# A four-layer graph network on one core: edge records kept in SBUF, last writes inside the rounds, rounds unrolled, new timetables

## Chip, core and metric

One core of a Trainium2 chip. The metric is the device time of one execution, in microseconds, as the median of several runs.

## What is computed

There are 100,000 nodes of 128 features and 25,000 directed edges (src uniform, dst sorted and denser at low numbers). Four layers follow each other; each normalizes x, applies a ReLU and adds a message-passing update to x.

```python
def reference(x, src, dst, edge_attr_2, edge_weight, ...):      # cut
    h = relu(layernorm(x));  x = x + L0(h)   # gcn: w = deg^-1/2[src] * weight * deg^-1/2[dst], 0 where src == dst
                                             # out = segment_sum(w * h[dst], src) + h / deg
    h = relu(layernorm(x));  x = x + L1(h)   # two sage convs: relu(mean over dst of h[src] @ Wl.T + b + h @ Wr.T), twice
    h = relu(layernorm(x));  x = x + L2(h)   # msg = relu([h[src], h[dst], edge_attr] @ mW1 + mb1) @ mW2 + mb2
                                             # upd = relu([h, mean over dst of msg] @ uW1 + ub1) @ uW2 + ub2 + h
                                             # out = layernorm(upd) * gamma + beta
    h = relu(layernorm(x));  x = x + L3(h)   # relu(h @ Wself.T + bself + (mean over src of h[dst] @ Wn.T + bn, 0 if none))
    return x
```

## The kernel before

Only nodes that an edge touches need the sums; the kernel works on 50 chunks of 512 edges (128 partitions x 4), with five chunk streams per round and ten rounds per stage, and it gathers and adds rows of tables in HBM (`node`, `sums`) with indirect DMAs that GpSimd (POOL) issues. All nodes also go through the layers as if they had no edge, in 18 dense streams of 512 rows spread over the stages (`SLOTS`); rows of nodes with edges are overwritten at the end. The stages are setup, gcn, sage1, sage2, mlp, mean and final, with a barrier of all engines between them. Inside a stage every engine runs its steps in a fixed order that a table (`TIMES`: a period and a time for every step, in units of 10 ns) gives; `rounds` emits the first and last rounds straight and the middle ones as a loop. Per chunk, the indices (`gidx`), leader indices (`aidx`, `lead`) and an edge record (`rec`) come from tables in HBM each time. The final stage writes the rows of dst nodes to the output in its rounds, keeps the rows of src nodes in HBM (`outs`, with their indices in `leadw`), and writes these in a tail behind the rounds, chunk after chunk.

Of the kernel before, what the change touches and what calls it, by code (L numbers as in the profile page):

```python
# [11 lines left out]
P = 128  # L12
# [26 lines left out]
SLOTS = {"gcn": range(0, 5), "sage1": range(5, 8), "sage2": range(8, 13), "mlp": range(13, 15), "mean": range(15, 18)}  # L39
# [3 lines left out]
def slot_base(m):  # L43
# [5 lines left out]
    "gcn": (8977, (  # L49
# [25 lines left out]
    )),  # L75
# [21 lines left out]
    )),  # L97
# [105 lines left out]
class Plan:  # L203
# [28 lines left out]
    def holder(self, s, name, i):  # L232
# [4 lines left out]
        while isinstance(j, int) and not 0 <= j < (RD if ps < G else ND):  # L237
            if j < -self.late - 2:
                return None
# [2030 lines left out]
```

## Time and profile before

| what | us |
|---|---|
| median of 3 runs (6038.02 to 6101.95) | 6042.21 |
| the profiled execution | 6062.23 |
| its span | 6060.5 |
| busy: PE, DVE, ACT, POOL | 4124.2, 4012.5, 3436.3, 3914.4 |

The profile gives the busy time of each engine, the granted TensorE clock as a share of full speed, the busy share of the DMA engines, and groups of instructions by line and tile, with what ended the idle time in front of them. "Issue" is time in which an engine waited for nothing that the profile shows.

### The profile page before, as it was taken

To read this page: it belongs to the slowest core of one execution; us is meant where nothing else is said; L and a number is where in the kernel's file an instruction comes from. 1 tells how busy PE (TensorE), PEld (TensorE's weight loads), DVE (VectorE), ACT (ScalarE), POOL (GpSimd) and SP (SyncE) were. 2 spreads that over 40 slices of the span, in tenths; PEclk is the share of its full clock that TensorE was granted. 3 is DMA by queue.
4 is the path that set the end of the run, shared out by engine and by line. 5 is a ranking of instruction groups with operands and counts; after the bars stand their busy time and mean duration, and the time that the engine had idled before them with its cause. 6 is when DMAs were issued, how large, how long until landed. Compare 5 with 4: busy or idle time off the path is not lost. (4 is left out here: it accounts for less than half of the span.)

```text
span 6060.5 us, 99225 instructions
## 1 busy us (share of the span) xinstructions
PE 4124.2 (68%) x24164; PEld 3260.4 (54%) x24164; DVE 4012.5 (66%) x19253; ACT 3436.3 (57%) x8552; POOL 3914.4 (65%) x3277
## 2 busy tenths in 40 slices
PE   4647666675766667888876888887798885666300
PEld 3435555553545445776755666665677774555300
DVE  4658776775977775767766766676688895666300
ACT  0026665665766665777765666666688884444200
POOL 5757777763666654666646777774577766666455
PEclk8768777786877788999987998999899997777655
DMA  9937878885787775777756766765455554666321
GB/s 232 317 87 170 199 177 197 190 208 132 169 198 186 188 164 151 191 183 191 191 114 181 197 189 171 189 183 117 118 130 133 130 119 121 173 168 179 99 75 61
DMA packets 1228052, 995.47 MB, mean 164 GB/s; under 512 B 307192, under 2 KB 962661, under 8 KB 1227571
## 3 DMA queue, kind: packets, MB, share of 16 engines
q1 hardware_dynamic: 470376, 481.55, 26.3%
q0 software_dynamic: 224000, 238.18, 22.7%
q10 hardware_dynamic: 533260, 271.51, 16.5%
q14 instruction: 314, 2.56, 0.1%
q8 instruction: 102, 1.67, 0.1%
HBM read 432.86 MB, written 561.75 MB: 164 GB/s over the span
## 5 line engine op out<-in xcount | busy, mean ns | idle before, releaser
L1074 POOL DMA_INDIRECT node<-sage_comb,sage_aidx x400 | 657.0, 1642 | 430.6 <-issue 345.9
L1074 POOL DMA_INDIRECT sums<-mean_comb,mean_aidx x200 | 333.3, 1667 | 157.4 <-issue 109.5
L1074 POOL DMA_INDIRECT node<-gcn_comb,gcn_aidx x200 | 329.4, 1647 | 161.0 <-issue 140.6
L1074 POOL DMA_INDIRECT sums<-mlp_comb,mlp_aidx x200 | 327.9, 1640 | 148.2 <-issue 107.9
L369 PE MATMUL sage_p<-ident,sage_dh 128*128 128x128 f32 x1056 | 182.0, 306 | 286.2 <-ACT sage_dh L363 268.1
L2030 POOL DMA_INDIRECT out<-final_last_rows,final_last_index x200 | 196.8, 984 | 189.2 <-DMA out<-final_last_rows,final_last_index 106.0
L376 PE MATMUL sage_p<-wT,sage_dhT 128*128 128x128 f32 x1408 | 288.5, 332 | 41.8 <-ACT sage_dhT L945 24.0
L369 PEld LDWEIGHTS sage_p<-ident,sage_dh 128*128 128x128 f32 x1056 | 130.7, 155 | 341.4 <-ACT sage_dh L363 301.9
L363 ACT ACTIVATE sage_dh<-sage_dx,sage_dn_shift,sage_dn_rstd 128x128 f32<-128x128 f32 x704 | 286.7, 482 | 31.6 <-DVE sage_dn_shift L352 28.5
L494 POOL DMA_INDIRECT mlp_a<-node,mlp_gidx x200 | 201.9, 1010 | 146.7 <-issue 55.1
L376 PEld LDWEIGHTS sage_p<-wT,sage_dhT 128*128 128x128 f32 x1408 | 244.1, 216 | 82.3 <-ACT sage_dhT L948 36.2
L494 POOL DMA_INDIRECT sage_agg<-node,sage_gidx x200 | 207.1, 1036 | 123.1 <-issue 57.4
L494 POOL DMA_INDIRECT sage_a<-node,sage_gidx x200 | 205.0, 1025 | 125.7 <-issue 98.0
L494 POOL DMA_INDIRECT mean_s<-sums,mean_gidx x200 | 206.1, 1030 | 113.4 <-issue 68.8
L494 POOL DMA_INDIRECT final_s<-sums,final_gidx x200 | 200.9, 1005 | 120.3 <-issue 47.2
L494 POOL DMA_INDIRECT xs<-in_x,idx x200 | 212.7, 1064 | 88.0 <-issue 47.4
L759 PE MATMUL hist<-lo,hi 128*126 128x400 f16 x800 | 195.2, 420 | 102.3 <-DVE lo L713 98.4
L2030 POOL DMA_INDIRECT out<-final_od,final_lead x200 | 209.1, 1045 | 77.0 <-issue 71.6
L380 PE MATMUL sage_p<-brow,ones 128*128 128x128 bf16 x1056 | 248.4, 235 | 0.0
L494 POOL DMA_INDIRECT gcn_sm<-small,gcn_gidx x200 | 203.1, 1015 | 61.0 <-issue 59.5
L494 POOL DMA_INDIRECT mlp_w<-node,mlp_gidx x200 | 202.9, 1014 | 61.0 <-issue 56.4
L494 POOL DMA_INDIRECT gcn_x<-in_x,gcn_gidx x200 | 198.7, 993 | 60.9 <-issue 60.9
(348 smaller groups left out, 15855.5 us busy)
## 6 DMA issues: line engine op xcount, KB each, us to landing
node<-b ACTq DMA_DIRECT2D x100, 1024.0 KB
sums<-zero_row ACTq DMA_DIRECT2D x100, 1024.0 KB
node<-zero_row ACTq DMA_DIRECT2D x50, 1152.0 KB
sage_krow<-key_rows SPq DMA_DIRECT2D x100, 256.0 KB
sage_dx<-in_x SPq DMA_DIRECT2D x88, 256.0 KB
out<-sage_dy SPq DMA_DIRECT2D x88, 256.0 KB, 3.2
gcn_dx<-in_x SPq DMA_DIRECT2D x55, 256.0 KB
out<-gcn_dy SPq DMA_DIRECT2D x55, 256.0 KB, 2.6
```

The lines of the kernel that those rows point to most:

```text
L363: tiles(lambda t: nc.scalar.activation(out[:, t, :], x[:, t, :], func, bias=b.sh[:, t:t + 1], scale=b.rs[:, t:t + 1])).then_inc(done, 1)
L369: return tiles(lambda t: nc.tensor.transpose(ps[:, t * P:(t + 1) * P], x[:, t, :], ident))
L376: last = nc.tensor.matmul(o, xT[:, t * P:(t + 1) * P], w, start=True, stop=plus is None and bias is None)
L380: last = nc.tensor.matmul(o, bias[0], bias[1], start=False, stop=True)
L494: pool.indirect_dma_start(out, None, table, bass.IndirectOffsetOnAxis(ap=idx[:, t:t + 1], axis=0), element_offset=offset).then_inc(signal, 16)
L759: last = nc.tensor.matmul(hist[0:HIGH, n, b, 0:LOW], hi[c][:, n * T + t, b * HIGH:(b + 1) * HIGH], lo[c][:, n * T + t, :], start=False, st ...
L1074: pool.indirect_dma_start(table, bass.IndirectOffsetOnAxis(ap=e.aidx[c][:, t:t + 1], axis=0), e.comb[c][:, t, :], None, element_offset=off ...
L2030: pool.indirect_dma_start(table, bass.IndirectOffsetOnAxis(ap=idx[:, first + t:first + t + 1], axis=0), rows[:, t, :], None, bounds_check= ...
```

## The change

Indices, records and leader indices live in SBUF for the whole program (`k.gidx`, `k.rec`, `k.leads`, `k.leadd`); their loads and stores and the tables for them go. All loops are unrolled (`rounds`, and those of setup), and the extra semaphore ticks with them. In the final stage dst rows of nodes that are also a src are dropped (index pushed past N where DISD > 0), src rows are written in the rounds (`write_s`), in a chain of their own beside that of `write_d`, and the gathered sums have two buffers; the tail goes. `mlp` puts its combined rows into the tile of matches. The zero fills of `sums` go by halves of each partition's run of rows (`fill_half`) in place of column halves, in pieces of 512 bytes. All timetables are new, and one dense stream moves from sage2 to gcn.

```diff
-SLOTS = {"gcn": range(0, 5), "sage1": range(5, 8), "sage2": range(8, 13), ...
+SLOTS = {"gcn": range(0, 6), "sage1": range(6, 9), "sage2": range(9, 13), ...
...
-    "gcn": (8977, (
+    "gcn": (8877, (
...
-    "sage1": (6308, (
+    "sage1": (6708, (
...
-    "sage2": (6832, (
+    "sage2": (6746, (
...
-    "mlp": (8959, (
+    "mlp": (9000, (
...
-    "mean": (6396, (
+    "mean": (6895, (
...
-    "final": (5141, (
+    "final": (7700, (
...
-def rounds(step, eng, plan):
...
-    for k in range(late + 1):
-        one_round(k)
-    with eng.Fori(late + 1, RD - 1) as k:
-        one_round(k)
-    for k in range(RD - 1, ND + late):
-        one_round(k)
+def rounds(step, plan):
+    for k in range(ND + plan.late):
+        for _, late, s, name in plan.items:
+            if 0 <= k - late < (RD if s < G else ND):
+                step(name, k - late, s)
...
+        self.gidx = sb("gidx", [P, NCH, 2 * T], I32)
+        self.rec = sb("rec", [P, NCH, RF], F32)
+        self.leads = sb("leads", [P, NCH, T], I32)
+        self.leadd = sb("leadd", [P, NCH, T], I32)
...
+def fill_half(eng, table, k, half, filled, c):
+    w = ZR * D
+    to = table.rearrange("(c p z) f -> c p (z f)", p=P, z=ZR)[c][:, half * w:(half + 1) * w]
+    eng.dma_start(to.rearrange("p (n f) -> p n f", f=D),
+                  k.zero[:, 0:D].unsqueeze(1).to_broadcast([P, ZR, D])).then_inc(filled, 16)
...
-                    fill(act, tb.sums, 0, D, k.zero[:, 0:D], e.filled, i * G + c)
+                    fill_half(act, tb.sums, k, 0, e.filled, i * G + c)
...
-                if name == "get_index" and not is_last(i):
-                    wait_alone(sp, e.ticks, e.gathered[c], (i + 1) * T * 16)
-                    load_index(sp, e, tb, i + 1, c)
...
-                    load_records(sp, e, tb, 1, i + 1, c)
+                    load_keys(sp, e, tb, 1, i + 1, c)
...
-                   Node("put_out", SYNC, 900, after=(("out", 0, 0),), main=False),
-                   Node("get_side", SYNC, 900, after=(("out", 0, 0),), main=False),
-                   Node("get_keys", SYNC, 2250, after=(("out", 0, 0), ("put_out", 0, 0), ("write_d", 0, 0)), main=False)])
+                    Node("write_s", GPSIMD, 2 * FETCH, after=(("out", 0, 0),), main=False, adds="src"),
+                    Node("get_side", SYNC, 900, after=(("out", 0, 0),), main=False)])
...
+                if name == "write_s":
+                    pool.wait_ge(e.done[c], at.after(i, "out"))
+                    write(name, y[c], rows_s[c], i, c)
+                if name == "fetch0" and not is_last(i) and i > 0:
+                    pool.wait_ge(e.done[c], at.after(i - 1, "mix3"))
...
-            write_last(0)
-            with pool.Fori(1, RD) as i:
-                write_last(i)
-            for c in L:
-                pool.wait_ge(last_written[c], RD * T * 16)
```

## Rows read from the trace of the kernel before

**Rows 1.** Busy time of the engines in four stretches: setup, gcn, final rounds, tail.

```profile
core 0: us, PE busy (x) PEld busy (x) DVE busy (x) ACT busy (x) POOL busy (x), PEclk, DMA share, GB/s
0.00:383.00 383.00, 198.31 (x814) 140.37 (x814) 208.65 (x883) 2.15 (x2) 232.28 (x271) 0.79 0.94 235
383.00:1440.00 1057.00, 715.88 (x4100) 570.56 (x4100) 759.11 (x4025) 655.28 (x1675) 733.82 (x605) 0.79 0.76 180
5060.00:5696.00 636.00, 411.20 (x2300) 325.58 (x2300) 393.61 (x1700) 272.83 (x650) 408.98 (x399) 0.78 0.60 163
5696.00:6060.00 364.00, 0.00 (x0) 0.00 (x0) 0.00 (x0) 0.00 (x0) 196.80 (x200) 0.50 0.23 71
```

**Rows 2.** Groups of the final stage's indirect writes on POOL, then one wait.

```profile
L2030 POOL DMA_INDIRECT out<-final_od,final_lead x200 | 209.1, 1045 | 77.0 <-issue 71.6 <-PE final_p L369 3.4 <-PE final_p L380 0.9
...
L2030 POOL DMA_INDIRECT out<-final_last_rows,final_last_index x200 | 196.8, 984 | 189.2 <-DMA out<-final_last_rows,final_last_index 106.0 <-issue 47.4 <-DMA final_last_rows<-out_src 35.8
...
POOL out L2030 <- DMA out<-final_last_rows,final_last_index: 106.0, 49, 2.2
```

**Rows 3.** Waits: total us, times, longest us; last row within 5150 to 6060 us.

```profile
POOL sage_agg L494 <- DMA sage_gidx<-gather_index: 44.5, 3, 43.9
POOL mlp_a L494 <- DMA mlp_gidx<-gather_index: 44.3, 1, 44.3
...
POOL sage_a L494 <- DMA sage_gidx<-gather_index: 27.3, 4, 23.3
...
POOL mean_s L494 <- DMA mean_gidx<-gather_index: 16.5, 2, 16.2
...
DVE final_junk L2195 <- DMA final_rec<-records: 77.6, 28, 5.4
```

More of the change, by code:

```diff
@@ L38 @@
 ND = RD + 1
-SLOTS = {"gcn": range(0, 5), "sage1": range(5, 8), "sage2": range(8, 13), "mlp": range(13, 15), "mean": range(15, 18)}
+SLOTS = {"gcn": range(0, 6), "sage1": range(6, 9), "sage2": range(9, 13), "mlp": range(13, 15), "mean": range(15, 18)}
 BLOCKS = 18
@@ L195, with __init__ @@
 class Node:
-    def __init__(self, name, eng, length, after=(), main=True, take=None, give=None, adds=False):
+    def __init__(self, name, eng, length, after=(), main=True, take=None, give=None, adds=None):
         self.name, self.eng, self.length, self.after, self.main = name, eng, length, after, main
@@ L217, in __init__ @@
         self.before = {}
-        for kind in ["table"] + sorted({n.take for n in node.values() if n.take is not None}):
-            if kind == "table":
-                takes = [(slot, late, s, name, name) for slot, late, s, name in self.items if node[s, name].adds]
+        chains = sorted({n.adds for n in node.values() if n.adds})
+        for kind in chains + sorted({n.take for n in node.values() if n.take is not None}):
+            if kind in chains:
+                takes = [(slot, late, s, name, name) for slot, late, s, name in self.items if node[s, name].adds == kind]
             else:
@@ L232, in holder @@
     def holder(self, s, name, i):
-        ps, ptake, gives, back = self.before[s, name]
-        j = i - back if back else i
-        while isinstance(j, int) and not 0 <= j < (RD if ps < G else ND):
-            if j < -self.late - 2:
-                return None
-            ps, ptake, gives, back = self.before[ps, ptake]
-            j = j - back
-        return ps, gives, j
+        while True:
+            s, name, gives, back = self.before[s, name]
+            i = i - back
+            if 0 <= i < (RD if s < G else ND):
+                return s, gives, i
+            if i < -self.late - 2:
+                return None
 def make_plan(streams, phase):
@@ L250, in make_plan @@
     return Plan(streams, period, when)
-def rounds(step, eng, plan):
-    late = plan.late
-    def one_round(k):
-        for _, l, s, name in plan.items:
-            if not isinstance(k, int) or 0 <= k - l < (RD if s < G else ND):
-                step(name, k - l if l else k, s)
-    for k in range(late + 1):
-        one_round(k)
-    with eng.Fori(late + 1, RD - 1) as k:
-        one_round(k)
-    for k in range(RD - 1, ND + late):
-        one_round(k)
+def rounds(step, plan):
[3 more added lines that the diff above has]
+                step(name, k - late, s)
 def tiles(f):
@@ L344, in norm_vector @@
     if name == pre + "mean_var":
-        wait_alone(dve, b.ticks, done, at.before(i, name))
+        dve.wait_ge(done, at.before(i, name))
         tiles(lambda t: nc.vector.bn_aggr(b.mv[:, t, :], b.st[:, t, :])).then_inc(done, 1)
@@ L423, in chunk_rows @@
 def chunk_rows(table, i, c):
-    return table[DynSlice(i * G + c, 1)].rearrange("c p f -> p c f")
+    return table[i * G + c]
 class Tables:
@@ L547, in setup_phase @@
         counted = [sem(f"counted{c}") for c in range(S)]
-        idx_set = [sem(f"idx_set{c}") for c in range(G)]
         gathered = [sem(f"gathered{c}") for c in range(G)]
@@ L602, in _ @@
             sp.dma_start(rec[:, :, EA:EA + 2 * T], tb.ea.rearrange("(c p t) k -> p c (t k)", p=P, t=T)).then_inc(rec_in, 16)
-            sp.wait_ge(index_in, 32)
-            sp.dma_start(tb.gidx.rearrange("c p k -> p c k"), gidx[:, :, :]).then_inc(recs_out, 16)
-            with sp.Fori(0, RD) as i:
+            for i in range(RD):
                 for c in range(G):
                     sp.wait_ge(gathered[c], (i + 1) * T * 16)
-                    sp.dma_start(chunk_rows(tb.xs, i, c), flat(xs[c][:, :, :]).unsqueeze(1)).then_inc(kept[c], 16)
+                    sp.dma_start(chunk_rows(tb.xs, i, c), flat(xs[c][:, :, :])).then_inc(kept[c], 16)
             sp.wait_ge(rows_set, 1)
@@ L660, in _ @@
             act.wait_ge(zero_set, 3)
-            with act.Fori(0, NCH) as c:
-                fill(act, tb.node, 0, W1, k.zero[:, :], filled, c)
+            for c in range(NCH):
+                fill_rows(act, tb.node, 0, W1, k.zero[:, 0:W1], filled, c)
             act.wait_ge(split_out, 1)
@@ L701, in _ @@
             assert links[0] == LINKS
-            with dve.Fori(0, NCH // S) as i:
+            for i in range(NCH // S):
                 for c in range(S):
-                    dve.wait_ge(led[c], at.before(i, "pick"))
-                    dve.wait_ge(counted[c], i + 1)
-                    nc.vector.tensor_copy(part[c][:, :].unsqueeze(1), parts[:, DynSlice(i * S + c, 1), :]).then_inc(led[c], 1)
-                for c in range(S):
-                    dve.wait_ge(led[c], at.before(i, "onehots"))
+                    if i > 0:
+                        dve.wait_ge(counted[c], i)
                     for n in range(2):
                         for t in range(T):
-                            a = 2 * n * T + t
-                            nc.vector.tensor_scalar(hi[c][:, n * T + t, :], iota[:, 0:2 * HIGH], part[c][:, a:a + 1], None, ALU.is_equal)
-                            last = nc.vector.tensor_scalar(lo[c][:, n * T + t, :], iota[:, :], part[c][:, a + T:a + T + 1],
-                                                           None, ALU.is_equal)
+                            part = parts[:, i * S + c, 2 * n * T + t:2 * n * T + t + T + 1]
+                            nc.vector.tensor_scalar(hi[c][:, n * T + t, :], iota[:, 0:2 * HIGH], part[:, 0:1], None, ALU.is_equal)
+                            last = nc.vector.tensor_scalar(lo[c][:, n * T + t, :], iota[:, :], part[:, T:T + 1], None, ALU.is_equal)
                     last.then_inc(led[c], 1)
-            for c in range(S):
-                dve.wait_ge(led[c], at.before(NCH // S, "pick"))
             dve.wait_ge(turned, 1)
@@ L752, in _ @@
                                      skip_group_check=True)
-            with pe.Fori(0, NCH // S) as i:
+            for i in range(NCH // S):
                 for c in range(S):
-                    pe.wait_ge(led[c], at.after(i, "onehots"))
+                    pe.wait_ge(led[c], i + 1)
                     for n in range(2):
@@ L989, in __init__ @@
         self.p = [banks[c % len(banks)] for c in L]
-        self.gidx = [sb(f"gidx{c}", [P, 2 * T], I32) for c in L]
-        self.aidx = [sb(f"aidx{c}", [P, T], I32) for c in L]
-        self.rec = [sb(f"rec{c}", [P, RF], F32) for c in L]
         self.krow = [sb(f"krow{c}", [P, CH], F32) for c in L]
         self.same = [sb(f"same{c}", [P, T, HALF], F32) for c in L]
-        self.comb = [sb(f"comb{c}", [P, T, width], F32) for c in L]
-        self.b = [Norm(sb, f"n{c}", k.ticks) for c in L]
+        if width is None:
+            self.comb = [x[:, 0:U, :].rearrange("p u (v f) -> p (u v) f", f=D) for x in self.same]
+        else:
+            self.comb = [sb(f"comb{c}", [P, T, width], F32) for c in L]
+        self.b = [Norm(sb, f"n{c}") for c in L]
         self.done = [sem(f"done{c}") for c in L]
-        self.gidx_in = [sem(f"gidx_in{c}") for c in L]
-        self.aidx_in = [sem(f"aidx_in{c}") for c in L]
-        self.rec_in = [sem(f"rec_in{c}") for c in L]
+        self.krow_in = [sem(f"krow_in{c}") for c in L]
         self.side_in = [sem(f"side_in{c}") for c in L]
@@ L1081, in edge_tail, with fetch_nodes @@
             + [Node("keep", SCALAR, 600, after=(("add1", 1, 0),), give=bank),
-               Node("add0", GPSIMD, ADD, after=(("keep", 0, 0),) + leads, main=False, adds=True),
-               Node("add1", GPSIMD, ADD, after=(("add0", 0, 200),), main=False, adds=True)])
-def fetch_nodes(pairs, free):
-    return [Node(f"fetch{n}", GPSIMD, FETCH, after=((free, 0, 0), ("get_index", 0, 0)) if n == 0 else ((f"fetch{n - 1}", 0, -2300),), main=False)
+               Node("add0", GPSIMD, ADD, after=(("keep", 0, 0),), main=False, adds="table"),
+               Node("add1", GPSIMD, ADD, after=(("add0", 0, 200),), main=False, adds="table")])
+def fetch_nodes(pairs, free, back=0):
+    return [Node(f"fetch{n}", GPSIMD, FETCH, after=((free, back, 0),) if n == 0 else ((f"fetch{n - 1}", 0, -2300),), main=False)
             for n in range(pairs)]
@@ L1131, in gcn_phase @@
         dis2 = [sb(f"dis2{c}", [P, T], F32) for c in L]
-        ends = [sb(f"ends{c}", [P, 2, T], F32) for c in L]
         dup = [sb(f"dup{c}", [P, T], F32) for c in L]
@@ L1185, in step @@
                     pool.wait_ge(e.done[c], at.after(i, "y"))
-                    wait_alone(pool, e.ticks, e.gidx_in[c], (i + 2) * 16)
                 if name.startswith("fetch") and not is_last(i):
-                    pair(int(name[5:]), c)
+                    pair(int(name[5:]), i + 1, c)
                 if name in ("add0", "add1"):
-                    add_pair(pool, e, plan, tb.node, name, i, c, 0)
+                    add_pair(pool, e, plan, tb.node, k.leads, name, i, c, 0)
             for c in L:
-                wait_alone(pool, e.ticks, e.gidx_in[c], 16)
                 for n in range(4):
-                    pair(n, c)
-            rounds(step, pool, plan)
+                    pair(n, 0, c)
+            rounds(step, plan)
             for c in L:
@@ L1218, in step @@
                                                                    in1=x[c][:, t, :], op0=ALU.mult, op1=ALU.add)).then_inc(e.done[c], 1)
-                leaders_vector(nc, dve, k, e, name, i, c, KS, SKS, e.comb[c][:, :, D], dup[c])
+                leaders_vector(nc, dve, k, e, name, i, c, KS, SKS, e.comb[c][:, :, D], dup[c], k.leads)
                 if name == "match":
-                    match_keys(nc, dve, e, i, c, KS, w[c])
+                    match_keys(nc, dve, k, e, i, c, KS, w[c])
             start_streams(dve, e, dn)
             dve.wait_ge(blank, G)
-            rounds(step, dve, plan)
+            rounds(step, plan)
         @block.scalar
@@ L1233, in step @@
                 if name == "fill":
-                    fill(act, tb.node, W1, W2, k.b12[:, 0, :], e.filled, i * G + c)
-                    fill(act, tb.node, W2, WT, k.b12[:, 1, :], e.filled, i * G + c)
+                    fill_rows(act, tb.node, W1, W2, k.b12[:, 0:D], e.filled, i * G + c)
+                    fill_rows(act, tb.node, W2, WT, k.b12[:, D:2 * D], e.filled, i * G + c)
                 edge_scalar_tail(nc, act, e, name, i, c, e.comb[c][:, :, 0:D])
-            rounds(step, act, plan)
+            rounds(step, plan)
             act.wait_ge(e.filled, NCH * 32)
@@ L1249, in step @@
                     combine_rows(nc, e.p[c], e.same[c], h[c]).then_inc(e.done[c], 1)
-            rounds(step, pe, plan)
+            rounds(step, plan)
 def sage1_phase(nc, k, tb, inp, out):
@@ L1282, in sage1_phase @@
         sumT = [sb(f"sumT{c}", [P, CH], F32) for c in L]
-        inv = [sb(f"inv{c}", [P, T], F32) for c in L]
         dis = [sb(f"dis{c}", [P, T], F32) for c in L]
@@ L1339, in step @@
                     pool.wait_ge(e.done[c], at.after(i, "x1"))
-                    wait_alone(pool, e.ticks, e.gidx_in[c], (i + 2) * 16)
                 if name.startswith("fetch") and not is_last(i):
-                    pair(int(name[5:]), c)
+                    pair(int(name[5:]), i + 1, c)
                 if name in ("add0", "add1"):
-                    add_pair(pool, e, plan, tb.node, name, i, c, W1)
+                    add_pair(pool, e, plan, tb.node, k.leadd, name, i, c, W1)
             for c in L:
-                wait_alone(pool, e.ticks, e.gidx_in[c], 16)
                 for n in range(2):
-                    pair(n, c)
-            rounds(step, pool, plan)
+                    pair(n, 0, c)
+            rounds(step, plan)
             for c in L:
@@ L1376, in step @@
                 norm_vector(nc, dve, e.done[c], at, i, "h_", name, e.b[c], x1[c])
-                leaders_vector(nc, dve, k, e, name, i, c, KD, SKD, count[c], dup[c])
+                leaders_vector(nc, dve, k, e, name, i, c, KD, SKD, count[c], dup[c], k.leadd)
                 if name == "match":
-                    match_keys(nc, dve, e, i, c, KD, e.rec[c][:, INVD:INVD + T])
+                    match_keys(nc, dve, k, e, i, c, KD, field(k, i, c, INVD))
             start_streams(dve, e, dn)
-            rounds(step, dve, plan)
+            rounds(step, plan)
         @block.scalar
@@ L1401, in step @@
                 edge_scalar_tail(nc, act, e, name, i, c, e.comb[c][:, :, :])
-            rounds(step, act, plan)
+            rounds(step, plan)
             act.wait_ge(e.filled, NCH * 16)
@@ L1416, in step @@
                     apply_columns(nc, e.p[c], sumT[c], k.wT[:, 0, :]).then_inc(e.done[c], 1)
-            rounds(step, pe, plan)
+            rounds(step, plan)
 def sage2_phase(nc, k, tb, inp, out):
@@ L1495, in step @@
                     pool.wait_ge(e.done[c], at.after(i, "mix"))
-                    wait_alone(pool, e.ticks, e.gidx_in[c], (i + 2) * 16)
                 if name.startswith("fetch") and not is_last(i):
-                    pair(int(name[5:]), c)
-                if name == "add0":
-                    wait_alone(pool, e.ticks, e.aidx_in[c], (i + 1) * 16)
+                    pair(int(name[5:]), i + 1, c)
                 if name in ("add0", "add1"):
-                    add_pair(pool, e, plan, tb.node, name, i, c, W2)
+                    add_pair(pool, e, plan, tb.node, k.leadd, name, i, c, W2)
             for c in L:
-                wait_alone(pool, e.ticks, e.gidx_in[c], 16)
                 for n in range(2):
-                    pair(n, c)
-            rounds(step, pool, plan)
+                    pair(n, 0, c)
+            rounds(step, plan)
             for c in L:
@@ L1523, in _ @@
             start_streams(dve, e, dn)
-            rounds(step, dve, plan)
+            rounds(step, plan)
         @block.scalar
@@ L1539, in step @@
                 if name == "fill":
-                    fill(act, tb.sums, D, 2 * D, k.zero[:, 0:D], e.filled, i * G + c)
+                    fill_half(act, tb.sums, k, 1, e.filled, i * G + c)
                 edge_scalar_tail(nc, act, e, name, i, c, e.comb[c][:, :, :])
-            rounds(step, act, plan)
+            rounds(step, plan)
             act.wait_ge(e.filled, NCH * 16)
@@ L1564, in step @@
                     apply_columns(nc, e.p[c], hT[c], k.wT[:, 2, :]).then_inc(e.done[c], 1)
-            rounds(step, pe, plan)
+            rounds(step, plan)
 def mlp_phase(nc, k, tb, inp, out):
@@ L1673, in _ @@
                 dense_sync(sp, dn, inp, out, "first", 0, d)
-            rounds(step, sp, plan)
+            rounds(step, plan)
             for c in L:
@@ L1694, in step @@
                     pool.wait_ge(e.done[c], at.after(i, "plus_d"))
-                    wait_alone(pool, e.ticks, e.gidx_in[c], (i + 2) * 16)
                 if name.startswith("fetch") and not is_last(i):
-                    pair(int(name[5:]), c)
-                if name == "add0":
-                    wait_alone(pool, e.ticks, e.aidx_in[c], (i + 1) * 16)
+                    pair(int(name[5:]), i + 1, c)
                 if name in ("add0", "add1"):
-                    add_pair(pool, e, plan, tb.sums, name, i, c, 0)
+                    add_pair(pool, e, plan, tb.sums, k.leadd, name, i, c, 0)
             for c in L:
-                wait_alone(pool, e.ticks, e.gidx_in[c], 16)
                 for n in range(4):
-                    pair(n, c)
-            rounds(step, pool, plan)
+                    pair(n, 0, c)
+            rounds(step, plan)
             for c in L:
@@ L1757, in _ @@
             start_streams(dve, e, dn)
-            rounds(step, dve, plan)
+            rounds(step, plan)
         @block.scalar
@@ L1780, in step @@
                 edge_scalar_tail(nc, act, e, name, i, c, e.comb[c][:, :, :])
-            rounds(step, act, plan)
+            rounds(step, plan)
         @block.tensor
@@ L1823, in step, with update_nodes @@
                     apply_columns(nc, p, col[c], k.wD[:, 4, :]).then_inc(done, 1)
-            rounds(step, pe, plan)
-UPDATE = ([Node("turn_u", TENSOR, 440, after=(("get_side", 1, 0),)), Node("uhT", SCALAR, 590),
-           Node("mix_u", TENSOR, 1350, after=(("fetch1", 1, 0),))]
-          + [Node("relu_u", SCALAR, 680), Node("mix_u2", TENSOR, 1540), Node("res", VECTOR, 690, after=(("put_out", 1, 0),))]
-          + ln("t_")
-          + [Node("gamma", VECTOR, 690), Node("beta", VECTOR, 690), Node("addx", VECTOR, 690)]
-          + ln("h3_")
-          + [Node("turn3", TENSOR, 440), Node("h3T", SCALAR, 590)])
+            rounds(step, plan)
+def update_nodes(kept):
+    return ([Node("turn_u", TENSOR, 440, after=(("get_side", 1, 0),)), Node("uhT", SCALAR, 590),
+             Node("mix_u", TENSOR, 1350, after=(("fetch1", 1, 0),))]
+            + [Node("relu_u", SCALAR, 680), Node("mix_u2", TENSOR, 1540), Node("res", VECTOR, 690, after=((kept, 1, 0),))]
+            + ln("t_")
+            + [Node("gamma", VECTOR, 690), Node("beta", VECTOR, 690), Node("addx", VECTOR, 690)]
+            + ln("h3_")
+            + [Node("turn3", TENSOR, 440), Node("h3T", SCALAR, 590)])
 def update_vector(nc, dve, k, e, name, i, c, x2, h2, y):
@@ L1959, in step @@
                     pool.wait_ge(e.done[c], at.after(i, "mix_u"))
-                    wait_alone(pool, e.ticks, e.gidx_in[c], (i + 2) * 16)
                 if name.startswith("fetch") and not is_last(i):
-                    pair(int(name[5:]), c)
-                if name == "add0":
-                    wait_alone(pool, e.ticks, e.aidx_in[c], (i + 1) * 16)
+                    pair(int(name[5:]), i + 1, c)
                 if name in ("add0", "add1"):
-                    add_pair(pool, e, plan, tb.sums, name, i, c, D)
+                    add_pair(pool, e, plan, tb.sums, k.leads, name, i, c, D)
             for c in L:
-                wait_alone(pool, e.ticks, e.gidx_in[c], 16)
                 for n in range(2):
-                    pair(n, c)
-            rounds(step, pool, plan)
+                    pair(n, 0, c)
+            rounds(step, plan)
             for c in L:
@@ L1989, in step @@
                 if name == "match":
-                    match_keys(nc, dve, e, i, c, KS, e.rec[c][:, INVS:INVS + T])
+                    match_keys(nc, dve, k, e, i, c, KS, field(k, i, c, INVS))
             start_streams(dve, e, dn)
-            rounds(step, dve, plan)
+            rounds(step, plan)
         @block.scalar
@@ L2004, in step @@
                 edge_scalar_tail(nc, act, e, name, i, c, e.comb[c][:, :, :])
-            rounds(step, act, plan)
+            rounds(step, plan)
         @block.tensor
@@ L2022, in step, with write_chunk, __init__ @@
                     apply_columns(nc, e.p[c], hT[c], k.wT[:, 5, :]).then_inc(e.done[c], 1)
-            rounds(step, pe, plan)
-def write_chunk(pool, table, rows, idx, first, signal):
+            rounds(step, plan)
+def write_chunk(pool, table, rows, idx, signal):
     for t in range(T):
-        pool.indirect_dma_start(table, bass.IndirectOffsetOnAxis(ap=idx[:, first + t:first + t + 1], axis=0), rows[:, t, :], None,
+        pool.indirect_dma_start(table, bass.IndirectOffsetOnAxis(ap=idx[:, t:t + 1], axis=0), rows[:, t, :], None,
                                 bounds_check=N - 1, oob_is_err=False).then_inc(signal, 16)
 class FinalSide:
-    def __init__(self, sb, sem, k, nodes, banks):
+    def __init__(self, sb, sem, nodes, banks):
         L = range(G)
         self.nodes, self.at, self.p = nodes, Counter(main_steps(nodes[0])), banks
-        self.gidx = [sb(f"gidx{c}", [P, 2 * T], I32) for c in L]
-        self.b = [Norm(sb, f"n{c}", k.ticks) for c in L]
+        self.b = [Norm(sb, f"n{c}") for c in L]
         self.done = [sem(f"done{c}") for c in L]
-        self.gidx_in = [sem(f"gidx_in{c}") for c in L]
         self.side_in = [sem(f"side_in{c}") for c in L]
-        self.gathered = [sem(f"gathered{c}") for c in L]
-        self.ticks = sem("ticks")
+        self.gathered = [[sem(f"gathered{c}_{b}") for b in range(2)] for c in L]
 def final_phase(nc, k, tb, out):
@@ L2072, in final_phase @@
         x2, h2, y, h3, od = (each(n, [P, T, D]) for n in ("x2", "h2", "y", "h3", "od"))
-        s34 = each("s34", [P, T, 2 * D])
+        s34 = [[sb(f"s34{c}_{b}", [P, T, 2 * D], F32) for b in range(2)] for c in L]
         hT, uT = each("hT", [P, CH]), each("uT", [P, CH])
-        rec = each("rec", [P, RF])
         krow = [sb(f"krow{c}", [P, 2, HALF], F32) for c in L]
-        lead = [sb(f"lead{c}", [P, 2, T], I32) for c in L]
         junk = [sb(f"junk{c}", [P, 2 * U, HALF], BF16) for c in L]
         seen = each("seen", [P, 2, U])
+        skip = each("skip", [P, T])
+        rows_d = [sb(f"rows_d{c}", [P, T], I32) for c in L]
+        rows_s = [sb(f"rows_s{c}", [P, T], I32) for c in L]
         ones = sb("ones", [P, HALF], BF16)
@@ new lines, in load_side, with load_first, load_out @@
+                sp.dma_start(flat(h2[c][:, :, :]), chunk_rows(tb.h2s, i, c)).then_inc(e.side_in[c], 16)
+            def load_first(i, c):
+                for n in range(2):
+                    sp.dma_start(krow[c][:, n, :], key_row(tb, 1 - n, i, c)[:, 0:HALF]).then_inc(keys_in[c], 16)
+            def load_out(i, c):
+                sp.dma_start(flat(od[c][:, :, :]), chunk_rows(tb.outd, i, c)).then_inc(out_in[c], 16)
+            def step(name, i, c):
+                if name == "get_out" and i > 0:
+                    sp.wait_ge(written["write_d"][c], i * T * 16)
+                    load_out(i, c)
+                if name == "get_keys" and not is_last(i):
+                    sp.wait_ge(e.done[c], at.after(i, "uniq"))
+                    load_first(i + 1, c)
@@ L2129, in _ @@
             for c in L:
-                load_index(sp, e, tb, 0, c)
                 load_side(0, c)
-                load_keys(0, c)
-            rounds(step, sp, plan)
-            for c in L:
-                sp.wait_ge(kept[c], RD * 32 + 1)
-            for c in L:
-                load_last(0, c)
-            with sp.Fori(1, RD) as i:
-                for c in L:
-                    wait_alone(sp, e.ticks, last_written[c], i * T * 16)
-                    load_last(i, c)
+                load_first(0, c)
@@ L2143, in _, with pair, write @@
+                load_out(0, c)
+            rounds(step, plan)
         @block.gpsimd
         def _(pool):
-            def pair(n, c):
+            def pair(n, i, c):
                 for t in (2 * n, 2 * n + 1):
-                    gather(pool, s34[c][:, t, :], tb.sums, e.gidx[c], t, e.gathered[c])
+                    gather(pool, s34[c][i % 2][:, t, :], tb.sums, k.gidx[:, i * G + c, t:t + 1], e.gathered[c][i % 2])
+            def write(name, rows, idx, i, c):
+                held = plan.holder(c, name, i)
+                if held is not None:
+                    prior, _, j = held
+                    pool.wait_ge(written[name][prior], (j + 1) * T * 16)
+                write_chunk(pool, out, rows, idx, written[name][c])
@@ L2149, in step @@
             def step(name, i, c):
                 if name == "write_d":
-                    pool.wait_ge(e.done[c], at.after(i, "widx"))
-                    held = plan.holder(c, name, i)
-                    if held is not None:
-                        pool.wait_ge(written[held[0]], (held[2] + 1) * T * 16)
-                    wait_alone(pool, e.ticks, out_in[c], (i + 1) * 16)
-                    write_chunk(pool, out, od[c], lead[c][:, 0, :], 0, written[c])
-                if name == "fetch0" and not is_last(i):
-                    pool.wait_ge(e.done[c], at.after(i, "mix3"))
-                    wait_alone(pool, e.ticks, e.gidx_in[c], (i + 2) * 16)
+                    pool.wait_ge(e.done[c], at.after(i, "rows"))
@@ L2160, in step @@
+                    pool.wait_ge(out_in[c], (i + 1) * 16)
+                    write(name, od[c], rows_d[c], i, c)
+                if name == "write_s":
[3 more added lines that the diff above has]
+                    pool.wait_ge(e.done[c], at.after(i - 1, "mix3"))
                 if name.startswith("fetch") and not is_last(i):
-                    pair(int(name[5:]), c)
+                    pair(int(name[5:]), i + 1, c)
@@ L2163, in _ @@
             nc.gpsimd.memset(ones[:, :], 1.0).then_inc(ones_set, 1)
             for c in L:
-                wait_alone(pool, e.ticks, e.gidx_in[c], 16)
                 for n in range(2):
-                    pair(n, c)
-            rounds(step, pool, plan)
+                    pair(n, 0, c)
+            rounds(step, plan)
             for c in L:
-                pool.wait_ge(written[c], RD * T * 16)
-            def write_last(i):
-                for c in L:
-                    if c > 0:
-                        pool.wait_ge(last_written[c - 1], (i + 1) * T * 16)
-                    elif not isinstance(i, int):
-                        pool.wait_ge(last_written[G - 1], i * T * 16)
-                    wait_alone(pool, e.ticks, last_in[c], (i + 1) * 32)
-                    write_chunk(pool, out, last_rows[c], last_index[c], 0, last_written[c])
@@ L2181, in _ @@
-            write_last(0)
-            with pool.Fori(1, RD) as i:
-                write_last(i)
-            for c in L:
-                pool.wait_ge(last_written[c], RD * T * 16)
+                pool.wait_ge(written["write_d"][c], RD * T * 16)
+                pool.wait_ge(written["write_s"][c], RD * T * 16)
         @block.vector
@@ L2210, in step @@
                                                    op0=ALU.max, op1=ALU.add).then_inc(e.done[c], 1)
-            start(dve, *e.done, *kept)
+            start(dve, *e.done)
             dve.wait_ge(ones_set, 1)
-            rounds(step, dve, plan)
+            rounds(step, plan)
         @block.scalar
@@ L2218, in step @@
                 update_scalar(nc, act, k, e, name, i, c, hT[c], uT[c], h3[c], y[c])
-            rounds(step, act, plan)
+            rounds(step, plan)
         @block.tensor
@@ L2223, in step @@
             def step(name, i, c):
-                update_tensor(nc, pe, k, e, name, i, c, h2[c], lambda t: s34[c][:, t, 0:D], h3[c], hT[c], uT[c])
+                s = s34[c][i % 2]
+                update_tensor(nc, pe, k, e, name, i, c, h2[c], lambda t: s[:, t, 0:D], h3[c], hT[c], uT[c],
+                              (e.gathered[c][i % 2], (i // 2 + 1) * T * 16))
                 if name == "mix3":
                     pe.wait_ge(e.done[c], at.before(i, name))
-                    rows_matmul(nc, e.p[c], hT[c], k.wT[:, 4, :], (k.ident[:, :], lambda t: s34[c][:, t, D:2 * D]),
+                    rows_matmul(nc, e.p[c], hT[c], k.wT[:, 4, :], (k.ident[:, :], lambda t: s[:, t, D:2 * D]),
                                 (k.ones[:, :], k.brow[:, 3, :])).then_inc(e.done[c], 1)
-            rounds(step, pe, plan)
+            rounds(step, plan)
 def gnn_program(nc, inp, out):
```

436 lines of the change are left out of this document (173 added, 263 removed), and 264 rows, old and new, of the table TIMES.

## The prediction

> Two places carry the change: the final stage with its tail, and the round order of the other stages.
>
> The tail of 364 us runs nothing but 200 indirect writes; PE, DVE and ACT are idle in it [rows 1]. A write takes 0.98 us, but each chunk of four waits for the one before it to land, 49 waits of 2.2 us, so the 50 chunks take about 7 us each [rows 2]. The change moves these writes into the final rounds. There POOL had 400 descriptors and was busy 409 of 636 us [rows 1]; with 600 it becomes the bound. At 1.03 us and 0.3 us of issue each [rows 2], 600 take about 800 us, and filling and draining the rounds adds 40 to 60. The final stage, 1000 us from 5060 to the end [rows 1], should so last about 850: 150 us less. The waits that end with the record load (77.6 us of DVE) and the index stores behind them go [rows 3], so nothing else should hold these rounds longer than POOL.
>
> Setup (383 us) loses the index copies on POOL, the picks on DVE and the loop edges: I estimate 20 us. The edge stages lose the index loads that their first gathers waited for, 44.5, 44.3, 27.3 and 16.5 us in total, most of it one wait per stage [rows 3]; much of such a wait is the turn between stages, so I count 20 to 30 us. Against that, the new timetables plan longer rounds for some stages (sage1 63.1 to 67.1 us, mean 64.0 to 69.0) and a sixth dense stream in gcn, whose rounds are already thick (DVE busy 759 of 1057 us [rows 1]). I let this eat 10 to 20 us. The fills move the same bytes in pieces of the same size and should change nothing.
>
> Sum: 6042 - 150 - 20 - 10 = about 5860 us.
>
> The strongest way to the other side: the order of work is fixed, so if the new tables put late additions and stores into the rounds and each of the five stages really runs 5 us longer per round, 50 rounds cost 250 us, which eats the whole gain: about 6110 us.
>
> I expect 5860 us, between 5690 and 6010, with chances of 0.82 faster, 0.09 the same and 0.09 slower.

## The result: slightly slower, and the profile after

The changed kernel took 6101.51 us (median of 31 runs, 6053.81 to 6128.65) beside 6055.85 us for the kernel before (31 runs); the ratio is 1.0059, with a 95% interval of 1.0042 to 1.0076. The profiled execution has a span of 6106.3 us, against 6060.5.

The barriers between the stages stand in both traces, so the difference of 46 us can be put down to stages. The lengths in us, from barrier to barrier:

| stage | before | after | difference |
|---|---|---|---|
| setup, with the small table | 383 | 357 | -27 |
| gcn | 1056 | 1288 | +232 |
| sage1 | 865 | 847 | -18 |
| sage2 | 886 | 857 | -29 |
| mlp | 1061 | 1009 | -51 |
| mean | 805 | 841 | +36 |
| final, with the tail before | 1004 | 907 | -97 |

The same views as before, of the kernel after. First the engines' busy time in setup, gcn and final (us, busy us and count of each engine, granted clock, DMA share, GB/s), which answers to [rows 1]:

```profile
0.00:356.00 356.00, 150.33 (x814) 107.83 (x814) 195.72 (x833) 2.15 (x2) 243.26 (x221) 0.81 0.96 250
357.00:1644.00 1287.00, 845.50 (x4760) 643.06 (x4760) 867.82 (x4520) 775.20 (x1950) 727.07 (x605) 0.78 0.62 151
5199.00:6106.00 907.00, 456.93 (x2300) 362.62 (x2300) 403.97 (x1900) 270.74 (x650) 604.50 (x601) 0.68 0.36 110
```

In gcn the sixth stream adds 109 us of DVE and 120 of ACT, but the stage grew by 232, and every engine is busy for a smaller share than before: DVE 867.82 of 1287 us against 759.11 of 1057. Some engine stands still for longer than before.

The indirect writes of the final stage, by groups ([rows 2] before):

```profile
L1929 POOL DMA_INDIRECT out<-final_y,final_rows_s x200 | 204.0, 1020 | 142.5 <-DVE final_y L2082 83.0 <-issue 52.7 <-DMA out<-final_y,final_rows_s 5.0
...
L1929 POOL DMA_INDIRECT out<-final_od,final_rows_d x200 | 201.8, 1009 | 71.0 <-issue 57.3 <-DVE final_rows_d L2076 7.9 <-DVE final_n_mean_var L331 2.1
```

The tail is gone: the wait for the chunk before fell from 106.0 us to 5.0. A new wait of 83.0 us came, for the rows that the stage itself computes (`final_y`).

The waits of the first gathers and of `final_junk` ([rows 3] before; total us, times, longest):

```profile
POOL sage_agg L484 <- POOLq L780: 100.5, 1, 100.5
...
POOL mlp_a L484 <- POOLq L780: 24.4, 1, 24.4
POOL mean_s L484 <- POOLq L780: 23.1, 1, 23.1
...
DVE final_junk L2059 <- DMA final_krow<-key_rows: 13.2, 2, 10.9
```

With the index loads gone, the first gathers wait for the barrier itself, so nearly all of the old wait was POOL idle while the other engines finished the stage. In the traces the first gather of sage1, sage2, mlp and mean starts 0.7 to 0.8 us behind the barrier, where it started 2.5 to 4.4 us behind it; all four together that is 9 us. Ahead of sage1 POOL idles for longer than before (100.5 against 44.5 us): behind its last add of gcn the changed kernel runs only dense streams, for 100 us. The wait of DVE for the record load fell from 77.6 to 13.2 us.

Last, what ScalarE and GpSimd waited for in gcn, by the waits of the kernel after (total us, times, longest):

```profile
ACT gcn_dhT L919 <- issue: 78.1, 9, 10.9
ACT gcn_dy L348 <- issue: 65.2, 11, 7.6
...
POOL node L1038 <- ACT gcn_comb L1061: 196.5, 22, 21.9
POOL node L1038 <- DMA node<-gcn_comb,leads: 76.2, 25, 6.3
```

The longest waits of the same kinds in the kernel before:

```profile
ACT gcn_dhT L951 <- issue: 39.7, 10, 4.8
ACT gcn_dn_std L360 <- issue: 39.0, 9, 6.3
...
POOL node L1074 <- issue: 140.6, 195, 7.3
POOL node L1074 <- DMA node<-gcn_comb,gcn_aidx: 20.4, 5, 4.9
```

There POOL never waited for the rows that ScalarE combines (`gcn_comb`). All of ScalarE's idle time in gcn that is put down to an issue adds up to 120 us before and 194 after.

And the DMAs of the table fills by their tile (issue time in ns: minimum, median, maximum; then first and last start):

```profile
L471 ACTq DMA_DIRECT2D node<-b x100: 520/2922/6771, 410.5 to 1607.6; - x100
```

The same line of the kernel before:

```profile
L489 ACTq DMA_DIRECT2D node<-b x100: 541/1207/7372, 479.7 to 1428.4; - x100
```

The fills are the `node<-b` DMAs, 1 MB each, two per chunk, issued by ScalarE. Their issue took 190 us of gcn before and 266 after, summed over the 100 instructions; a part of it ran beside ScalarE's own steps. A piece of the timeline of the changed kernel shows why (start us, length us, engine, line; in brackets the idle time before):

```profile
737.91 0.52 ACTq L471 DMA_DIRECT2D node<-b  x1
...
738.47 2.63 ACTq L471 DMA_DIRECT2D node<-b  x1
...
741.22 4.00 ACTq L471 DMA_DIRECT2D node<-b  x1
...
745.25 5.39 ACTq L471 DMA_DIRECT2D node<-b  x1
750.68 0.69 ACT L919 ACTIVATE gcn_dhT<-gcn_p,bcol 128x512 f32<-128x512 f32 x1 [8.57 <-issue]
...
758.24 0.52 ACTq L471 DMA_DIRECT2D node<-b  x1
...
758.79 4.02 ACTq L471 DMA_DIRECT2D node<-b  x1
```

The first fill here is issued in 0.5 us; those close behind it take 2.6, 4.0, then 5.4 us, and ScalarE's next step waits until they are issued (8.57 us of idle time before the step at 750.68). In the new order of gcn the fills of four of the five chunks stand at 4.2, 7.0, 14.9 and 16.4 us of the planned round of 88.8 us; before they stood at 0.9, 24, 34, 69 and 80 us of 89.8.

### The profile page after: what moved, and what is told of

Read it like the earlier page. It is cut to its first block and busy times, and to the rows that moved or that the text cites. A ratio compares the mean times of both kernels' runs of the same rounds, so it can differ in the third digit from the quotient of the medians.

```text
span 6106.3 us, 85299 instructions
## 1 busy us (share of the span) xinstructions
PE 4169.4 (68%) x24252; PEld 3248.0 (53%) x24252; DVE 4050.2 (66%) x19392; ACT 3465.4 (57%) x8552; POOL 3903.4 (64%) x3227
## 5 line engine op out<-in xcount | busy, mean ns | idle before, releaser
L1038 POOL DMA_INDIRECT node<-sage_comb,leadd x400 | 650.6, 1626 | 453.4 <-DMA node<-sage_comb,leadd 311.8
L1038 POOL DMA_INDIRECT node<-gcn_comb,leads x200 | 326.2, 1631 | 325.3 <-ACT gcn_comb L1061 196.5
L1038 POOL DMA_INDIRECT sums<-mean_comb,leads x200 | 331.3, 1657 | 164.8 <-DMA sums<-mean_comb,leads 98.4
L1038 POOL DMA_INDIRECT sums<-mlp_same,leadd x200 | 325.1, 1626 | 120.8 <-issue 61.4
L484 POOL DMA_INDIRECT sage_agg<-node,gidx x200 | 206.8, 1034 | 190.7 <-POOLq L780 100.5
L361 PE MATMUL gcn_p<-wT,gcn_dhT 128*128 128x128 f32 x1056 | 223.6, 341 | 131.1 <-ACT gcn_dhT L913 74.3
L348 ACT ACTIVATE sage_dh<-sage_dx,sage_dn_shift,sage_dn_rstd 128x128 f32<-128x128 f32 x616 | 253.0, 482 | 88.8 <-DVE sage_dn_shift L337 88.2
L1929 POOL DMA_INDIRECT out<-final_y,final_rows_s x200 | 204.0, 1020 | 142.5 <-DVE final_y L2082 83.0
L484 POOL DMA_INDIRECT xs<-in_x,gidx x200 | 234.8, 1174 | 84.7 <-issue 60.7
L484 POOL DMA_INDIRECT mean_s<-sums,gidx x200 | 207.9, 1040 | 125.2 <-issue 56.1
L484 POOL DMA_INDIRECT sage_a<-node,gidx x200 | 203.9, 1019 | 74.7 <-issue 57.0
```

The lines of the kernel that those rows point to most:

```text
L348: tiles(lambda t: nc.scalar.activation(out[:, t, :], x[:, t, :], func, bias=b.sh[:, t:t + 1], scale=b.rs[:, t:t + 1])).then_inc(done, 1)
L361: last = nc.tensor.matmul(o, xT[:, t * P:(t + 1) * P], w, start=True, stop=plus is None and bias is None)
L484: pool.indirect_dma_start(out, None, table, bass.IndirectOffsetOnAxis(ap=idx, axis=0), element_offset=offset).then_inc(signal, 16)
L1038: pool.indirect_dma_start(table, bass.IndirectOffsetOnAxis(ap=leads[:, i * G + c, t:t + 1], axis=0), e.comb[c][:, t, :], None, element_off ...
L1929: pool.indirect_dma_start(table, bass.IndirectOffsetOnAxis(ap=idx[:, t:t + 1], axis=0), rows[:, t, :], None, bounds_check=N - 1, oob_is_er ...
```

## Experiments

Two theories on gcn's 232 us stood against each other at first: A, its new contents (sixth stream, new order, crowded fills), and B, the records in SBUF and the unrolled code. Within A, A1 is the volume of the sixth stream and A2 the order, the fills above all. A2 has two forms: ScalarE stands still while a fill is issued (A2a), or the crowded traffic of the fills slows gathers and adds (A2b). The first four runs were made on one chip, where the kernel before took 6087.22 us (median of 7 runs); the last two on another, where it took 6063.16 us (one run). Lengths of stages are from the barriers in each trace.

**The stream and two orders put back.**

```diff
+SLOTS = {"gcn": range(0, 5), "sage1": range(5, 8), "sage2": range(8, 13), ...
-    "gcn": (8877, (
+    "gcn": (8977, (          # the old rows, less the steps that are gone
-    "sage2": (6746, (
+    "sage2": (6832, (
```

> The changed kernel, with the dense stream put back from gcn to sage2 and these two stages in the old timetables (steps that are gone left out); all else as changed. Theory A (the sixth dense stream and the new order of gcn cost the time): gcn falls from 1288 us to about 1055, sage2 lasts 860 to 885, the program about 5890. Rival B (records and indices in SBUF or the unrolled code slow gcn): gcn stays above 1200 and the program above 6020.

It took 5965.65 us, a ratio of 0.9805 (0.9743 to 0.9867) to the kernel before on that chip. gcn lasted 1090 us and sage2 885:

```profile
332.00:1421.00 1089.00, 735.77 (x4100) 586.12 (x4100) 753.71 (x4025) 658.51 (x1675) 733.89 (x605) 0.80 0.70 174
```

POOL's wait from its last add of gcn to its first gather of sage1:

```profile
POOL sage_agg L399 <- POOLq L695: 32.1, 1, 32.1
```

Records in SBUF and unrolled code are the same here, and gcn lost 198 of its 232 us: theory A holds for these. The 34 us that are left against the kernel before, whose trace is not from this chip, may be B or the chip. The program came out 75 us above what was expected: gcn 35 above its 1055, and sage1 (876 us) and mean (849) longer than in the first trace of the changed kernel.

**The sixth stream left out, the new order kept.**

```diff
-SLOTS = {"gcn": range(0, 6), ...
+SLOTS = {"gcn": range(0, 5), ...       # the eleventh row of gcn's timetable goes
```

> The changed kernel, with the sixth dense stream of gcn left out and the new order of the other ten streams kept; the rows of that stream are computed nowhere. If the volume of the sixth stream costs the time (A1), gcn falls to 1055 to 1110 us and the program to about 5900. If the new order costs it (A2), gcn stays above 1180 us and the program above 5990.

It took 6086.56 us (one run), and gcn lasted 1292 us, as long as the 1288 with six streams:

```profile
332.00:1624.00 1292.00, 790.48 (x4100) 595.10 (x4100) 785.47 (x4025) 672.60 (x1675) 726.97 (x605) 0.74 0.61 146
```

PE and DVE ran the same instructions as in the run before this one (4100 and 4025), but the stage was 202 us longer. The order costs the time (A2); leaving the volume out (A1) gave nothing back. The fills' issue took 270 us and ScalarE's idle time by issue 188, against 187 and 118 in the run before this one.

**Only the fills moved apart.**

```diff
 # place of "fill" in gcn's timetable, one entry in each of the five chunk rows
-9293, 10367, 19391, 23681, 18458
+9293, 11067, 21720, 23495, 25270
```

> The changed kernel, with only the places of the five table fills in the order of gcn's ScalarE changed: one fifth of a round apart, where four of them stood within about 12 us of each other. If fills that follow closely block ScalarE while they are issued and that costs the time (A2), the issue of the fills falls from 279 us to 200 or less and gcn from 1288 us by 60 to 150. If the volume of the sixth stream costs it (A1), gcn stays within 30 us of 1288.

It took 5973.21 us, a ratio of 0.9815 (0.9759 to 0.9871) to the kernel before, where the changed kernel has 1.0059. gcn lasted 1157 us with all six streams, 131 less than the 1288 of the changed kernel and 136 less than the five streams with crowded fills took on this same chip. Of the five places four are new. Its busy time in gcn:

```profile
333.00:1489.00 1156.00, 794.97 (x4760) 604.11 (x4760) 866.74 (x4520) 774.40 (x1950) 727.30 (x605) 0.84 0.69 169
```

Its waits in gcn, and the one behind it:

```profile
ACT gcn_dh L263 <- issue: 26.5, 20, 2.5
...
POOL node L953 <- DMA node<-gcn_comb,leads: 87.4, 31, 6.1
POOL node L953 <- ACT gcn_comb L976: 67.4, 14, 16.3
...
POOL sage_agg L399 <- POOLq L695: 101.3, 1, 101.3
```

The DMAs of its fills, as above:

```profile
L386 ACTq DMA_DIRECT2D node<-b x100: 520/1186/3790, 386.1 to 1466.0; - x100
```

The issue of the fills fell from 266 to 142 us (the 279 of the expectation is more than the 100 issues add up to), ScalarE's idle time by issue from 194 to 64 us, and POOL's wait for the rows that ScalarE combines from 196.5 to 67.4 us. Its wait for adds to land did not fall (76.2 to 87.4 us), so there the traffic of crowded fills shows no cost.

POOL's last add of gcn ends 1056 us behind the start of the stage, and 1059 us in the run with gcn's old order, on the same chip. So the 67 us by which gcn is still longer than there (1157 against 1090) lie behind the last add, where only dense streams run: POOL waits 101.3 us there in place of 32.1. In the two runs with five streams in the new order this wait is 90.5 and 90.6 us, so most of it belongs to the order and not to the sixth stream.

**All five stages in the old orders.**

```diff
+SLOTS = {"gcn": range(0, 5), "sage1": range(5, 8), "sage2": range(8, 13), ...
-    "gcn", "sage1", "sage2", "mlp", "mean": new timetables
+    "gcn", "sage1", "sage2", "mlp", "mean": the old ones, less the steps that are gone
```

> The changed kernel, with the old dense streams and the old timetables in gcn, sage1, sage2, mlp and mean; final as changed. If the new orders gave what sage1 and mlp gained and cost what mean lost, then sage1 is back at 864 us, mlp at 1060 and mean at 805, and the program lasts about 5920. If the loads and loops that went gave the gains, sage1 is at most 850, mlp at most 1015 and mean at most 805, and the program lasts about 5850.

It took 5858.17 us (one run). gcn lasted 1088 us, sage1 838, sage2 886, mlp 1010, mean 801 and final 901. So the gains of sage1 and mlp (865 and 1061 us before) come from the loads and loops that went. The new orders of mean and of sage1 cost time: in the three runs on this chip that kept them, mean took 839 to 849 us and sage1 856 to 876, 37 to 47 and 17 to 37 us more than here. The old orders with the rest of the change are the fastest of all that was tried: 0.96 of the kernel before on this chip.

**The fills issued by SyncE.**

```diff
 # gcn, ScalarE
-                if name == "fill":
-                    fill_rows(act, tb.node, W1, W2, k.b12[:, 0:D], e.filled, i * G + c)
-                    fill_rows(act, tb.node, W2, WT, k.b12[:, D:2 * D], e.filled, i * G + c)
 # gcn, SyncE
+                if name == "fill":
+                    fill_rows(sp, tb.node, W1, W2, k.b12[:, 0:D], e.filled, i * G + c)
+                    fill_rows(sp, tb.node, W2, WT, k.b12[:, D:2 * D], e.filled, i * G + c)
```

> The changed kernel, with the table fills of gcn issued by SyncE in place of ScalarE, in the same, crowded places of the order. If what costs the time is that ScalarE stands still while a fill is issued (A2a), gcn falls from 1288 us to 1150 or less and the program to about 5970. If it is the crowded traffic of the fills, which slows gathers and adds (A2b), gcn stays above 1230 us and the program above 6040.

It took 6148.78 us (one run), and gcn lasted 1326 us. By the number this is the side of A2b, but the waits show another thing:

```profile
ACT gcn_dy L348 <- issue: 0.6, 2, 0.3
POOL node L1038 <- DMA node<-gcn_comb,leads: 59.7, 25, 5.7
ACT gcn_dy L348 <- DMA out<-gcn_dy: 216.4, 10, 24.8
```

ScalarE's issue waits are gone, and POOL waits less for adds to land (59.7 us against 76.2). In their place ScalarE waits once per round, ten times 21.6 us, for a store of dense rows that goes through SyncE's queue together with the crowded fills, and POOL waits 267.2 us for the rows that ScalarE combines. The run moved the hold from one queue to another, so it does not part A2a from A2b.

**Five streams, fills apart.**

```diff
-SLOTS = {"gcn": range(0, 6), ...
+SLOTS = {"gcn": range(0, 5), ...       # the eleventh row of gcn's timetable goes
-9293, 10367, 19391, 23681, 18458
+9293, 11067, 21720, 23495, 25270
```

> The changed kernel, with the fills of gcn spread over the round and its sixth dense stream left out (its rows are computed nowhere). It shows what the sixth stream costs where fills do not block: if its volume is worth its share, 60 to 100 us, gcn lasts 1040 to 1080 us against 1137 with six; if the stage has room for it, gcn stays above 1110.

It took 6020.31 us (one run), and gcn lasted 1197 us, longer than the 1157 with six streams (the 1137 of the expectation leaves out the first 20 us of the stage). The granted clock of gcn was 0.77 where it was 0.84 with six, and it ran on the other chip, where the 200 gathers of setup take 1178 ns each instead of 1000 with the same code. Whether the chip or the missing work lowered the clock is not parted. So the price of the sixth stream stays open; that it is not the main cause rests on the second run.

## Why the prediction was wrong

The forecast was 5860 us; the change measured 6101.51.

- **The main cause of the measured outcome is the place of gcn's table fills in the new order.** Gcn went from 1056 to 1288 us. ScalarE issues 100 fills of 1 MB there. In the new order four of five chunks' fills stand within 12 us of a planned round of 88.8 us. A fill that followed others closely took up to 6.8 us to issue, against 0.5 us alone; the issues took 266 us of the stage (190 before), and ScalarE's idle time that ends with an issue grew from 120 to 194 us. POOL waited 196.5 us for rows that ScalarE combines, where it had not waited for them before. With nothing moved but four of the five places of the fills, gcn took 1157 us on another chip and the program 5973.21 us, a ratio of 0.9815 to the kernel before in place of 1.0059. That is 131 of the 232 us; the idle time by issue was 64 us and POOL's wait 67.4. On that same chip the new order with crowded fills took 1292 us in gcn, with one stream less to do. Another 60 us lie at the end of the stage: from POOL's last add to the barrier, where only dense streams run, it took 99.7 us after and 39.5 before.
- **The step that failed** was the one that priced the orders: new timetables and a sixth dense stream in gcn were to eat 10 to 20 us, and the fills, with the same bytes in pieces of the same size, were to change nothing. The bytes were the same indeed; what changed was when they were issued. With gcn and sage2 in their old orders and streams, all else as changed, gcn took 1090 us and the program 5965.65; with all five edge stages in the old orders it took 5858.17 (one run). Even by the plan the price was too low: rounds 4 us longer in sage1 and 5 in mean are some 90 us over ten rounds each. On one chip the new order of mean took 839 to 849 us in three runs against 801 with the old one, and that of sage1 856 to 876 against 838.
- **The list of steps priced the fills too low.** The kernel's list gives a fill of gcn the length 450, and gave it 900 before the change, on a scale where a `norm` step of four activations of 483 ns stands as 1700; the issue of its two DMAs took 5.3 us on average, and 3.8 us before.
- **The stated way to the slow side came close by luck.** It was that each of five stages would run 5 us longer per round, to 6110 us. The time came to 6101.51, but from gcn alone (23 us per round) and mean (4), while sage1, sage2 and mlp got faster. That a fixed order can lose the gain was right; where it would lose it was not.
- **The sixth stream was not the main cause.** Without it, and with the fills still crowded, gcn took 1292 us on another chip, instead of 1288; on that same chip the old order of the same five streams took 1090.
- **The final stage was mis-sized.** It was to fall from 1004 to 850 us and fell to 907. POOL's own work came out near the sum: 604.5 us busy and 163.7 us of issue for 600 descriptors, 768 in all where 800 were counted. Wrong was that nothing else would hold these rounds: POOL waited another 127 us, 83.6 of them for `final_y` and 18.9 for the last matmuls of a chunk.
- **The loads that went were worth more than forecast, by another road.** The waits of the first gathers of sage1 and mlp, 44.5 and 44.3 us, were nearly all time in which POOL idled until the stage before had ended: with the loads gone, waits of 24.4 us (mlp) and 100.5 us (sage1) end with the barrier, and the four first gathers start only 9 us earlier in all, measured from it. Yet mlp fell from 1061 to 1009 us, and was 1010 in its old order too, so what went inside the rounds paid, not the order.
- **Setup came out near the forecast:** 27 us less, where 20 were forecast. The changed setup took 332 us on another chip and 357 here, so a difference of this size could come from the chip alone, and the agreement is in part luck.

The Trainium skill, "DMA: Bandwidth & Descriptors", section "Issuing engines are not separate DMA queues", says that the time to initiate a DMA is usually small relative to the DMA itself. A fill that met no unfinished fill agrees: 0.52 us to issue against some 5.4 us until its last packet was moved. Of the changed kernel's 100 fills, 43 met more than one and a quarter unfinished fills and took 4.1 us (median) to issue; for these it does not hold, and the measurement decides.

What stays open: that a blocked ScalarE is the whole of the fills' cost is inferred from the waits. Issuing them from SyncE blocked the dense stores instead, and gcn took 1326 us; and moving the fills apart also changed which steps stand behind them. With the fills apart and six streams gcn was still 67 us longer than in the old order with five streams on the same chip (1157 against 1090). All of this lies behind POOL's last add, where only dense streams run; with five streams in the new order that end is about as long, so most of it is the order's, but the price of the sixth stream is not measured. Its exchange with sage2 (844 against 885 us) gives back 41 us.

## What to carry to other kernels

A fixed order of work must price the issue of large DMAs as work of the engine that issues them, and keep them apart, even where nothing waits for their data. When a change moves transfers without changing their bytes, look in the trace for what stands behind them in the same engine's queue. Split the difference by stages at the barriers before explaining it: a sum near zero here hid gains of 222 us and losses of 268.

## What the runs showed of the hardware

- The issue of a 1 MB fill in 512-byte rows depended on how much of the fills before it was still to be moved, counted by the DMA packets of its queue in the trace. With the fills apart, all 50 that met none took 0.52 to 0.54 us, and the 50 that met up to one took 1.8 to 3.8 us. In the changed kernel 43 met 1.25 to 1.72 unfinished fills and took 3.5 to 6.8 us. The longest single issue was 7.6 us, in the run with gcn and sage2 in their old orders.
- Where TensorE was held up more, its granted clock was lower and the same matmuls took longer. On one chip, with the same 4100 matmuls, gcn's mean granted clock was 0.80 of 2.4 GHz in the old order and 0.74 with the fills crowded (PE busy 735.77 and 790.48 us); with six streams and the fills apart it was 0.84. The trace has two levels only, 1.2 and 2.4 GHz, so the mean tells how the time was shared between them. In the changed kernel TensorE stood still for 3.2 us until 739.60 us and for 7.4 us until 751.42, the second time for the ScalarE step at 750.68 that stood behind the fills, and the clock was at 1.2 GHz from 739.7 to 756.8 us. The Trainium skill, "TensorE: Matmul & The Clock Gate", section "What's actually happening", says that the throttled state is the default and activity releases it; the rows agree, as the clock stood at 0.50 in the old tail, which has no matmul.
- Taking work out of a fixed order did not shorten the stage: without the sixth stream PE had 660 matmuls less (4100 against 4760) and gcn took 1292 us against 1288 (the two traces are from different chips, with a granted clock of 0.74 and 0.78).
- The same setup code took 332 us in the four runs on one chip and 356 to 357 us in the runs elsewhere, with gathers of 1000 and 1174 to 1178 ns. Differences of that size between traces of different chips need not be effects of a change.
